# Attention: a new order of every engine's round, and the row of maxima sent straight from SBUF

### What does this kernel compute?

```python
def _L0_attn_ref(x, W_qkv, b_qkv, W_o, b_o):
    ...
    qkv = x @ W_qkv.T + b_qkv
    ...
    scores = jnp.einsum('bhqd,bhkd->bhqk', Q, K) / np.sqrt(D_HEAD)
    causal = jnp.triu(jnp.full((t, t), -jnp.inf, dtype=scores.dtype), k=1)
    attn = jax.nn.softmax(scores + causal, axis=-1)
    O = jnp.einsum('bhqk,bhkd->bhqd', attn, V)
    O = O.transpose(0, 2, 1, 3).reshape(b, t, d)
    return O @ W_o.T + b_o

x = x + _L0_attn_ref(_layernorm(x, axis=-1), L0_attn_W_qkv, L0_attn_b_qkv, L0_attn_W_o, L0_attn_b_o)
```

### What was edited?

The row of maxima goes in one transfer from `shiftT` in SBUF to the row of `Qs`, and the DRAM buffer and its semaphore are gone. The sync engine sends the first half's row ahead of the store of `xn2T`. The order of instructions in the round is new on TensorE, ScalarE, VectorE and GpSimd; the work is put in functions, and the norms, the statistics, the score and the cuts are separate steps. No arithmetic differs.

```diff
-    SIDE = [("v", B), ("shift1", C), ("x2T", R), ("oT", E), ("logits", R), ("onT", E), ("x1T", A),
-            ("shift0", B), ("qk", A), ("proj", E)]
+    SIDE = [("shift1", C), ("v", B), ("x2T", R), ("oT", E), ("logits", R),
+            ("onT", E), ("x1T", A), ("shift0", B), ("qk", A), ("proj", E)]
...
             side_data(sp, j, c, f"shift{half}")
-            sp.dma_start(shift_rows[p][heads, :].rearrange("h (t k) -> (h t) k", t=TPB), shiftT[:, half, :]
-                         ).then_inc(shift_out[half], 16)
-            wait_alone(sp, shift_out[half], 16 * b + 16)
             sp.dma_start(Qs[p][SHIFT_ROW:SHIFT_ROW + 1, heads, :].rearrange("p h t -> p (h t)"),
-                         shift_rows[p][heads, :].rearrange("(o h) t -> o (h t)", o=1)
-                         ).then_inc(shift_in[half][p], 16)
+                         shiftT[:, half, :]).then_inc(shift_in[half][p], 16)
...
+            if on(j, c, B):
+                send_shift(j, c, B, 0)
             if on(j, c, R):
                 b, p, n = seq(j, c, R)
                 side_data(sp, j, c, "x2T")
                 sp.dma_start(xT[:, bass.ds(b * T, T)], xn2T[:, :]).then_inc(xT_out, 16)
-            if on(j, c, B):
-                send_shift(j, c, B, 0)
...
             if on(j, c, lag - 1):
-                act.wait_ge(shift_out[half], 16 * b)
+                _, pp, pn = seq(j, c, lag - 1)
+                wait_alone(act, shift_in[half][pp], 16 * pn + 16)
             nc.scalar.activation(shiftT[:, half, :], src[0:H, 0:P], ACT.Copy).then_inc(drained, 1)
```

The new order of each round; the four functions are those of TensorE, ScalarE, VectorE and GpSimd, in this order:

```diff
+        def iteration(j, c):
+            scores(j, c, 0)
+            shifted_scores(j, c, 0)
+            scores(j, c, 1)
+            transpose_shift(j, c, C, 1)
+            shifted_scores(j, c, 1)
+            project_values(j, c)
+            scores(j, c, 2)
+            shifted_scores(j, c, 2)
+            scores(j, c, 3)
+            shifted_scores(j, c, 3)
+            weigh(j, c, E, 3)
+            scores(j, c, 4)
+            transpose_norm2(j, c)
+            shifted_scores(j, c, 4)
+            scores(j, c, 5)
+            transpose_outputs(j, c)
+            router(j, c)
+            shifted_scores(j, c, 5)
+            scores(j, c, 6)
+            weigh(j, c, C, 0)
+            transpose_weighed(j, c)
+            transpose_norm1(j, c)
+            shifted_scores(j, c, 6)
+            scores(j, c, 7)
+            shifted_scores(j, c, 7)
+            transpose_shift(j, c, B, 0)
+            project_queries_keys(j, c)
+            scores(j, c, 8)
+            shifted_scores(j, c, 8)
+            project_outputs(j, c)
+            scores(j, c, 9)
+            shifted_scores(j, c, 9)
+            scores(j, c, 10)
+            weigh(j, c, C, 1)
+            shifted_scores(j, c, 10)
+            scores(j, c, 11)
+            shifted_scores(j, c, 11)
+            weigh(j, c, C, 2)
...
+        def iteration(j, c):
+            exponentials(j, c, 0)
+            exponentials(j, c, 1)
+            exponentials(j, c, 2)
+            copy_shift(j, c, C, 1)
+            copy_outputs(j, c, E, 1)
+            copy_norm2(j, c)
+            exponentials(j, c, 3)
+            exponentials(j, c, 4)
+            exponentials(j, c, 5)
+            copy_weighed(j, c)
+            copy_norm1(j, c)
+            exponentials(j, c, 6)
+            copy_shift(j, c, B, 0)
+            exponentials(j, c, 7)
+            score_decay(j, c)
+            copy_queries_keys(j, c)
+            exponentials(j, c, 8)
+            exponentials(j, c, 9)
+            copy_outputs(j, c, C, 0)
+            exponentials(j, c, 10)
+            exponentials(j, c, 11)
...
+        def iteration(j, c):
+            stats1(j, c)
+            mean1(j, c)
+            reduce_scores(j, c, 0)
+            norm2(j, c, 0)
+            reduce_scores(j, c, 1)
+            add_value_bias(j, c)
+            norm2(j, c, 1)
+            reduce_scores(j, c, 2)
+            reduce_scores(j, c, 3)
+            norm1(j, c, 0)
+            invert_sums(j, c)
+            norm1(j, c, 1)
+            weighed(j, c)
+            keep_logits(j, c)
+            reduce_scores(j, c, 4)
+            reduce_scores(j, c, 5)
+            reduce_scores(j, c, 6)
+            reduce_scores(j, c, 7)
+            reduce_scores(j, c, 8)
+            one_and_decay(j, c)
+            add_residual(j, c)
+            stats2(j, c)
+            mean2(j, c)
+            reduce_scores(j, c, 9)
+            score(j, c)
+            reduce_scores(j, c, 10)
+            reduce_scores(j, c, 11)
...
+        def iteration(j, c):
+            inverse_deviation(j, c, A, 0, ln1_stat, ln1_var, ln1_rstd)
+            cut(j, c, 0, 0)
+            cut(j, c, 0, 1)
+            cut(j, c, 1, 0)
+            cut(j, c, 1, 1)
+            add_output_bias(j, c)
+            cut(j, c, 2, 0)
+            split(j, c, 0)
+            cut(j, c, 2, 1)
+            split(j, c, 1)
+            split(j, c, 2)
+            cut(j, c, 3, 0)
+            inverse_deviation(j, c, E, 1, ln2_stat, ln2_var, ln2_rstd)
+            cut(j, c, 3, 1)
+            split(j, c, 3)
```

More of the change, by code:

```diff
@@ L287, in scores @@
         def scores(j, c, i):
+            if not on(j, c, B):
+                return
             b, p, n = seq(j, c, B)
@@ L328, in weigh @@
         def weigh(j, c, lag, g):
+            if not on(j, c, lag):
+                return
             b, p, n = seq(j, c, lag)
@@ L348, in weigh @@
             last.then_inc(pv_done, 1)
-        def iteration(j, c):
[L351 to L424, removed]
@@ new lines, in project_values @@
+        def project_values(j, c):
+            if not on(j, c, B):
+                return
+            dst, filled = fill(j, c, "v")
+            _, p, _ = seq(j, c, B)
+            side_data(pe, j, c + B - A, "x1T")
+            for t in range(TPB):
+                last = nc.tensor.matmul(dst[:, t * D:(t + 1) * D], xn1T[:, p, t * P:(t + 1) * P],
+                                        w.wv[:, :], start=(t == 0), stop=(t == TPB - 1),
+                                        skip_group_check=True)
+            last.then_inc(filled, 1)
@@ new lines, in transpose_norm2, with transpose_outputs @@
+        def transpose_norm2(j, c):
+            if not on(j, c, R):
+                return
+            b, p, n = seq(j, c, R)
+            dst, filled = fill(j, c, "x2T")
+            pe.wait_ge(ln2_out, 2 * b + 2)
+            for t in range(TPB):
+                last = nc.tensor.transpose(dst[:, t * P:(t + 1) * P], xn2[:, t, 0:D], w.ident[:, :])
+            last.then_inc(filled, 1)
+        def transpose_outputs(j, c):
+            if not on(j, c, E):
+                return
+            b, p, n = seq(j, c, E)
+            pe.wait_ge(o_drained, SETS * b + SETS)
+            dst, filled = fill(j, c, "oT")
+            for t in range(TPB):
+                for g in range(SETS):
+                    last = nc.tensor.transpose(dst[:, (SETS * t + g) * P:(SETS * t + g + 1) * P],
+                                               OT[:, p, g, t * P:(t + 1) * P], w.ident[:, :])
+            last.then_inc(filled, 1)
@@ new lines, in router @@
+        def router(j, c):
+            if not on(j, c, R):
+                return
+            dst, filled = fill(j, c, "logits")
+            side_data(pe, j, c, "x2T")
+            for t in range(TPB):
+                last = nc.tensor.matmul(dst[:, t * E0:(t + 1) * E0], xn2T[:, t * P:(t + 1) * P],
+                                        w.router0[:, :], start=(t == 0), stop=(t == TPB - 1),
+                                        skip_group_check=True)
+            last.then_inc(filled, 1)
@@ new lines, in transpose_weighed, with transpose_norm1 @@
+        def transpose_weighed(j, c):
+            if not on(j, c, E):
+                return
+            dst, filled = fill(j, c, "onT")
+            side_data(pe, j, c, "oT")
+            for t in range(TPB):
+                last = nc.tensor.transpose(dst[:, t * P:(t + 1) * P], On[:, t, :], w.ident[:, :])
+            last.then_inc(filled, 1)
+        def transpose_norm1(j, c):
+            if not on(j, c, A):
+                return
+            b, p, n = seq(j, c, A)
+            dst, filled = fill(j, c, "x1T")
+            pe.wait_ge(ln1_out, 2 * b + 2)
+            for t in range(TPB):
+                last = nc.tensor.transpose(dst[:, t * P:(t + 1) * P], xn1[:, t, :], w.ident[:, :])
+            last.then_inc(filled, 1)
@@ new lines, in project_queries_keys @@
+        def project_queries_keys(j, c):
+            if not on(j, c, A):
+                return
+            b, p, n = seq(j, c, A)
+            dst, filled = fill(j, c, "qk")
+            side_data(pe, j, c, "x1T")
+            nc.tensor.matmul(dst[:, 0:T], w.wq[:, :], xn1T[:, p, :], start=True, stop=False,
+                             skip_group_check=True)
+            nc.tensor.matmul(dst[:, T:2 * T], w.wk[:, :], xn1T[:, p, :], start=False, stop=True,
+                             skip_group_check=True).then_inc(filled, 1)
```

(195 more changed lines are left out.)

152 lines of the change are left out of this document (10 added, 142 removed).

### What did one profiled run look like?

One profiled execution on the slowest core, in us unless ns is written; L12 is line 12 of the kernel. 1 busy time (PEld: TensorE's weight loads), 2 busy tenths in 40 slices (PEclk: granted clock), 3 DMA queues, 4 the chain that ended last, 5 costly groups with the idle time before them and its releaser, 6 DMA issues. The chain is left out here.

```text
span 1495.9 us, 33447 instructions
## 1 busy us (share of the span) xinstructions
PE 1184.5 (79%) x9397; PEld 892.3 (60%) x9399; DVE 962.4 (64%) x2795; ACT 598.9 (40%) x1399; POOL 731.7 (49%) x947
## 2 busy tenths in 40 slices
PE   1688888888888888699899967888885268999871
PEld 1466666666666665366566635766665167888640
DVE  3576677767677775766466635788866595677533
ACT  0255555555555555111244412444452104555310
POOL 4465666666566664001255347654321005555376
PEclk9999899999899999899999968999998558999995
DMA  9544455454555442600133311021000002335325
GB/s 200 125 116 108 114 121 121 108 124 109 117 121 116 110 122 56 241 24 11 28 84 79 69 41 29 22 51 29 15 16 15 29 0 55 79 75 74 61 53 154
DMA packets 120801, 120.55 MB, mean 81 GB/s; under 512 B 21088, under 2 KB 108608, under 8 KB 115744
## 3 DMA queue, kind: packets, MB, share of 16 engines
q1 hardware_dynamic: 111200, 99.84, 26.4%
q0 software_dynamic: 9536, 19.90, 7.3%
HBM read 72.63 MB, written 41.03 MB: 76 GB/s over the span
## 5 line engine op out<-in xcount | busy, mean ns | idle before, releaser
L587 DVE TENSOR_REDUCE neg_max<-s 128x2 f32<-128x512 f32 (+1 forms) x384 | 251.9, 682 | 108.4 <-PE s L303 108.0
L450 ACT ACTIVATE probs<-st 128x512 f32<-128x512 f32 x384 | 221.3, 593 | 186.6 <-PE st L324 178.2
L616 POOL TENSOR_SCALAR_AFFINE_SELECT probs<-probs 128x512 f32<-128x512 f32 x256 | 161.1, 638 | 179.5 <-ACT probs L450 179.1
L1074 POOL DMA_INDIRECT e_xs<-table,e_at x170 | 161.3, 949 | 130.8 <-DVE e_h L1186 58.4
L324 PE MATMUL st<-Qs,Ks 73*128 73x256 bf16 (+1 forms) x1024 | 157.6, 259 | 46.8 <-DMA Qs<-shift_rows 45.6
L303 PE MATMUL s<-Ks,Qs 128*128 128x128 bf16 (+1 forms) x1536 | 162.6, 232 | 39.6 <-DMA Qs<-zeros_bf 38.5
L1132 PE MATMUL e_gb<-e_gu,e_xsT 128*128 x522 | 178.5, 453 | 0.5 <-DVE e_h L1186 0.4
L303 PEld LDWEIGHTS s<-Ks,Qs 128*128 128x128 bf16 (+1 forms) x1536 | 123.6, 105 | 65.1 <-DMA Qs<-zeros_bf 26.2
L1169 ACT ACTIVATE e_gate<-e_gb,e_xs 128x128 f32<-128x128 f32 (+1 forms) x261 | 94.5, 398 | 111.5 <-PE e_gb L1132 111.3
L1180 DVE COPY e_hT<-e_hb 128x256 f32<-128x256 f32 x170 | 72.1, 424 | 82.7 <-PE e_hb L1141 82.7
L345 PE MATMUL o<-probs,V 128*32 128x256 f32 (+1 forms) x2048 | 115.6, 346 | 0.9 <-POOL probs L616 0.9
(11 more groups left out here) (212 smaller groups left out, 2368.0 us busy)
## 6 DMA issues: line engine op xcount, KB each, us to landing
Ks<-k_parts SPq DMA_DIRECT2D x96, 192.0 KB
Qs<-q_parts SPq DMA_DIRECT2D x96, 192.0 KB
e_sorted_y<-e_ys SPq DMA_DIRECT2D x41, 256.0 KB, 2.2
k_parts<-parts SPq DMA_DIRECT2D x32, 192.0 KB, 2.1
q_parts<-parts SPq DMA_DIRECT2D x32, 192.0 KB, 2.4
table<-xn SPq DMA_DIRECT2D x32, 132.0 KB, 2.2
table<-xn SPq DMA_DIRECT2D x8, 528.0 KB, 4.0
q_parts<-parts SPq DMA_DIRECT2D x32, 128.0 KB, 2.3
```

Source lines behind the costliest of these rows:

```text
L450: nc.scalar.activation(probs[g][:, part * 512:(part + 1) * 512], st_bank[i % ST_BANKS][:, :], ACT.Exp, scale=scale).then_inc(exp_done, 1)
L587: nc.vector.tensor_reduce(by_tile[:, t, h1:h1 + nh], s_bank[i % S_BANKS][:, 0:nh * (t + 1) * P].rearrange("p (h k) -> p h k", h=nh), AX.X, ...
L616: nc.gpsimd.affine_select(out=tile, in_=tile, compare_op=ALU.is_ge, fill=0.0, base=0, pattern=[[0, GH], [1, P]], channel_multiplier=-1).th ...
L1074: nc.gpsimd.indirect_dma_start(out=xs[u][:, :], out_offset=None, in_=m.table, in_offset=bass.IndirectOffsetOnAxis(ap=at[c][:, u:u + 1], ax ...
```

### What were the times without the change?

| | before |
|---|---|
| median of 3 runs | 1502.41 us (1500.92 to 1504.66) |
| the profiled execution | 1497.64 us, span 1495.9 us |
| PE busy | 1184.5 us (79%) |
| DVE busy | 962.4 us (64%) |
| ACT busy | 598.9 us (40%) |
| POOL busy | 731.7 us (49%) |
| HBM read, written | 72.63 MB, 41.03 MB |

### What was predicted before the run?

The prediction took transfers, not a full engine, to bound the attention round. It put 2.1 us gained against 0.5 us new idle, net 1.7 us as written, over 31 rounds: 1502 - 53 = 1449 us, range 1420 to 1485 us.

### What happened to the run time?

Run time went down by 2.5%.

| | before | after |
|---|---|---|
| median us (runs) | 1501.99 (4) | 1463.69 (4), 1463.34 to 1463.91 |
| ratio, 95% interval | | 0.9748 (0.9729 to 0.9767) |
| span of the profiled execution | 1495.9 | 1461.8 |
| PE, DVE busy us | 1184.5, 962.4 | 1170.8, 950.7 |

The account below looks back on a forecast made before the run.

Parts of the forecast that it names:

- The round is held by transfers: Attention rounds: no engine is full; TensorE waits last for stack and row of maxima, 0.6 and 1.5 us a round.
- 1.5 us a round go with the second transfer: Row of maxima: one transfer instead of two through DRAM lands about when the stack does, saving 1.5 us a round.
- The earlier issue of the stack gives another 0.6 us: Queries and keys: no second row transfer stands ahead of their load, so TensorE's 0.6 us wait a round goes.
- The forecast's 1.3 us for the earlier issue: Sync engine: the load of queries and keys is issued some 1.3 us earlier in the round.
- The table's store is no longer held up: VectorE's wait for this store, 1.5 us a round, was to go in part.
- The knot at unit 6 costs TensorE 0.5 us: Unit 6's scores need the bank of unit 4's reduction, now behind more VectorE work: 0.5 us new idle a round.
- The stated way to end slower: Unit 6's bank wait, with router matmuls waiting for ScalarE, costs over 2.5 us a round: about 1520 us; slower 0.08.
- The sum: Attention rounds: 2.1 us gain less 0.5 us new idle, written as net 1.7 us; over 31 rounds 53 us.
- the range: Whole kernel's time: 1420 to 1485 us around the predicted 1449 us.

Follow-up runs that it names:

- the direct row alone: Kernel before in its old order, with the row of maxima sent in one transfer from shiftT to Qs, without the DRAM buffer: 1516.6 us, ratio 1.0102.

### Why was the prediction right in its time and not in its reasons?

**The main cause.** The kernel had two limits close to each other, and the change took away both. One was the row of maxima in two transfers: the sync engine stood 6.0 us a round for the first of the two, once a round behind the load of the stack of queries and keys (9.7 us), and so sent the next load late. The other was the old order of the engines, which with TensorE waiting for no transfer takes 18 us a round, against 17.2 us before. With the direct row alone the kernel took 1516.6 us and with the new order alone 1506.9 us, against 1502.7 us before; together they take 1463.7 us against 1502.0. Of the order, GpSimd's part is enough for the time measured: the direct row with GpSimd's new order alone took 1462.2 us against 1496.3 (ratio 0.9768, where the whole change has 0.9748). A third limit, the stack's load, holds the round of the kernel after: with the rows of half the heads left out of the load, that kernel took 1392.5 us.

**"The round is held by transfers" was half of it.** TensorE's waits ended last on transfers, 2.1 us a round, and the prediction took that for the whole story. The transfers did hold it: with GpSimd's new order and the row still in two transfers the kernel took 1500.3 us. But the kernel before, with the rows of half the heads left out of the stack's load, took 1515.6 us. An order of engines that hides behind a wait for a transfer comes out once the wait goes: with the direct row alone TensorE waited 1.5 us a round for the weighed values and 1.2 us for the second norm. In the kernel before the same two waits were 0.4 and 0.05 us a round. That VectorE and GpSimd get ahead while TensorE stands still for the stack and the row is argued from the timelines and was not tried by itself.

**"1.5 us a round go with the second transfer" held only with the other half of the change.** The prediction took the whole wait for the row as gain. The wait fell from 34.4 us to 0 in 400 us. What it was worth depended on the order: nothing with the old one (1516.6 us), 2.3% with GpSimd's order (1462.2 us), 2.5% with all of the order.

**"The earlier issue of the stack gives another 0.6 us" missed.** It was expected to end TensorE's wait for the stack. That wait rose from 0.6 to 2.0 us a round. The load takes 9.7 us and is issued once the pieces are stored and the row is sent, 5.2 or 6.6 us after the first scores in the rounds shown; the sum is the round, 14.9 and 16.3 us in turn. That this loop sets the round is shown by the kernel after with the rows of half the heads left out of the load: 1392.5 us, some 70 us less. The forecast's 1.3 us for the earlier issue was about right (1.4 us in the mean), but in this loop it is the gain, and not a part to be added to the 1.5 us of the row's wait.

**"The table's store is no longer held up" was right.** VectorE's wait for it fell from 35.1 us to 0. What this alone brought was not tried.

**"The knot at unit 6 costs TensorE 0.5 us" missed.** The prediction feared the work put ahead of VectorE's reduction of unit 4, and held that the scores of unit 6 need its bank. With three banks in turn unit 6 uses the bank of unit 3, and unit 7 that of unit 4; in the kernel after, TensorE waited for a reduction 0.4 us in 25 rounds. VectorE waits at the inverse of the sums 23.0 us in 25 rounds for the transposed outputs, 0.9 us a round, but TensorE does not wait for the weighed values at all any more (9.8 us before). The new order moved that wait to an engine which has room (VectorE is busy 297.1 of 400 us). The stated way to end slower, over 2.5 us a round at this knot, did not occur.

**The sum.** 2.1 us less 0.5 us are 1.6 us a round and not the 1.7 us that the prediction wrote, so its 53 us should have been 50 and its 1449 us some 1452. Measured were 1.4 us a round and 38 us, to 1463.7 us. In the two profiled executions the time from the first to the last reduction of the scores fell from 539.6 to 496.4 us, 43 us, which is 31 rounds of 1.4 us; what follows took 8.5 us more, 917.7 against 909.2 us. Why is open: the other runs have 911 to 919 us there, with either order. That the time lay within the range owes something to luck: two terms were wrong in opposite ways (0.6 us expected off the wait for the stack, which rose by 1.4 us, and 0.5 us that was never paid), and that the order had to change for any gain at all was not in it.

**The clock, which the sum left out.** It is why the direct row alone is slower than before: idle time a round stayed (2.8 and 2.7 us), and busy time rose from 14.4 us at a granted clock of 0.94 to 15.4 us at 0.87. It is also most of why GpSimd's order is worth so much beside the direct row. Between 100 and 500 us TensorE was busy 339.8 us in 22.1 rounds with the direct row alone, 15.4 us a round at a granted clock of 0.87, and 341.7 us in 25.1 rounds with GpSimd's new order added, 13.6 us a round at 0.99; idle time was 2.7 and 2.3 us a round. So of the 2.1 us or so between the two rounds 1.8 is the same work with more of it at the lower clock. The full clock is 2.4 GHz, the lower one 1.2 GHz; in the kernel after the same four matmuls of 72 rows take 0.40 us at the one and 0.63 us at the other. By the Trainium skill ("TensorE: Matmul & The Clock Gate", Terms) the penalty is the time at the low level times one half; as an estimate from that page, a mean of 0.87 and one of 0.99 over 400 us are 104 and 8 us at the low level, so 52 and 4 us of penalty. The traces agree in size: against the difference of 48 us, 1.8 us a round in 22 rounds are 40 us.

### What carries over to other kernels?

When the last wait of a round goes, look for what becomes last next, and do not read it off the waits of now: a slow order of the engines can hide whole behind a wait for a transfer. To find out, take the transfer's bytes away in an experiment before paying for the change; here half of the stack's load would have shown that the old order was no faster without it. Try the parts of a large reordering one by one as well: here one engine's part, with the direct row, measured the same as all four. Where loads feed a pipeline, add up the loop from one issue to the next, the issue's own conditions included, and place the last piece of work that the issue needs as early in its engine's order as its data allow.

### What did the hardware show that was not expected?

**The clock falls on gaps that are not long.** With the direct row alone TensorE's only long waits were 1.2 and 1.5 us, with work between them, and yet after them it ran at half clock for 3 to 7 us in nearly every round (granted clock 0.87). With the waits at 0.75 us instead of 1.5 us it stayed at 0.99, though its idle time a round was nearly the same, 2.3 against 2.7 us. The kernel after pays too: after each 3.5 us wait for the stack it runs 3 to 6 us at half clock (mean 0.93).

**A norm on VectorE takes twice as long beside GpSimd.** The same 128x128 operation of the second norm took 378 ns in the kernel before (mean, 100 to 400 us), where a wait kept it clear of GpSimd's subtraction, and 784 ns with the direct row alone, where it ran at the same time (from 251.36 us, the subtraction from 251.64 us). The Trainium skill ("GPSIMD Engine Reference", Specifications) says that GpSimd shares its SBUF interfaces with VectorE and that some of VectorE's instructions contend for them. These runs agree, without isolating it: no run here has the norm moved by itself.

**A small transfer is as late as the queue ahead of it.** In the kernel before the row's first transfer was issued at 308.73, and the second, which waited for it, at 314.78, 0.35 us after the scores on the stack ahead of it began. The Trainium skill ("DMA: Bandwidth & Descriptors", Queues, rings and completion order) says that each DMA engine takes descriptors in the order of its ring; the trace agrees. In the kernel after the direct row, 4 KB a transfer, landed after 1.7 us at best and 7.8 us at worst (median 2.8).

**What stays open.** That TensorE's busy time fell from 14.4 to 13.7 us a round at nearly the same clock was not followed further. What of GpSimd's new order brings its gain, the second piece moved up or the cuts taken one by one, was not tried apart. Nor was it tried what the other three engines' moves bring one by one. All of them together, with GpSimd's old order and the direct row, took 1475.4 us, most of the gain by another way.
